# Graph layer: three banks for picked rows and two for the sums, instead of two and three

**Profile.** The page is one execution under the profiler, slowest core; times in us unless marked ns, Lnnn a source line. Parts: engine busy times, 40 slices in busy tenths (PEclk is TensorE's granted clock), DMA queues, the critical chain, the costliest instruction groups (busy, mean ns, idle before and its releaser), DMA issues.

```text
span 506.3 us, 13385 instructions
## 1 busy us (share of the span) xinstructions
PE 454.6 (90%) x4713; PEld 383.2 (76%) x4713; DVE 383.3 (76%) x1289; ACT 299.4 (59%) x443; POOL 341.5 (67%) x336
## 2 busy tenths in 40 slices
PE   1607999999999999999999999999999999999753
PEld 0406888888888888888888888888888778888553
DVE  6604678888888887888788778778778778697665
ACT  4107666666666666667657567567566657564502
POOL 0477777777777777778777778777777777780000
PEclk9956899999999999999999999999999999999955
DMA  5366444343333433342333334224324222000000
GB/s 160 85 89 187 130 119 102 85 123 81 113 95 79 115 73 102 72 117 65 86 82 75 91 65 103 74 56 104 63 55 94 48 58 49 8 7 3 2 2 17
DMA packets 29694, 39.68 MB, mean 78 GB/s; under 512 B 8428, under 2 KB 15095, under 8 KB 29614
## 3 DMA queue, kind: packets, MB, share of 16 engines
q1 hardware_dynamic: 17632, 34.79, 24.3%
q0 software_dynamic: 10400, 2.68, 7.0%
q10 hardware_dynamic: 1582, 1.18, 0.8%
HBM read 37.93 MB, written 0.70 MB: 76 GB/s over the span
## 4 chain that ended last, share of the span: by engine, by line
PE 67%; DVE 15%; issue 7%; DMA 4%; DVEq 3%; SPq 3%; ACT 1%
PE picked L555 27%; PE sums L576 22%; PE hps L536 9%; PE zps L597 7%; DVE acc L851 5%; DVE mx L800 4%; DMA pix<-pick_table 3%; DVE prod L827 2%; SPq L316 2%; DVE hot L787 1%; PE hps L693 1%; PE picked L693 1%; DVEq L843 1%; DVEq L295 1%; DMA prod<-pick_src 1%
## 5 line engine op out<-in xcount | busy, mean ns | idle before, releaser
L388 POOL DMA_INDIRECT mx<-x_table,src_sb x325 | 340.3, 1047 | 114.8 <-issue 98.8
L555 PE MATMUL picked<-pick_hi,hot 128*128 128x208 f16 x918 | 187.2, 258 | 21.2 <-DVE mx L800 17.1
L576 PE MATMUL sums<-prod,hid 128*65 128x80 f32 (+8 forms) x1568 | 190.5, 261 | 0.0
L555 PE MATMUL picked<-pick_lo,hot 128*128 128x208 f16 x918 | 186.2, 257 | 0.0
L800 DVE TENSOR_REDUCE mx<-picked 128x32 f32<-128x416 f32 (+1 forms) x241 | 136.0, 565 | 42.0 <-PE picked L555 40.9
L436 ACT ACTIVATE s_sb<-sums 65x480 f32<-65x480 f32 (+5 forms) x206 | 108.1, 534 | 94.2 <-PE sums L576 90.0
L576 PEld LDWEIGHTS sums<-prod,hid 128*65 128x65 f32 x1568 | 160.7, 139 | 1.6 <-issue 0.6
L555 PEld LDWEIGHTS picked<-pick_hi,hot 128*128 128x128 f16 x918 | 91.2, 99 | 58.6 <-issue 32.8
L851 DVE TENSOR_TENSOR acc<-z_sb,acc 128x4 f32 (+8 forms) x784 | 110.6, 166 | 28.8 <-DVE acc L851 15.0
L827 DVE TENSOR_TENSOR prod<-mx,within 128x512 f32<-128x512 f32 (+8 forms) x98 | 106.0, 1082 | 21.6 <-DMA mx<-x_table,src_sb 14.3
L555 PEld LDWEIGHTS picked<-pick_lo,hot 128*128 128x128 f16 x918 | 91.2, 99 | 2.2 <-issue 0.3
(11 more groups left out here) (89 smaller groups left out, 79.2 us busy)
## 6 DMA issues: line engine op xcount, KB each, us to landing
pix<-pick_table SPq DMA_DIRECT2D x20, 320.0 KB
pix<-pick_table SPq DMA_DIRECT2D x21, 288.0 KB
pix<-pick_table SPq DMA_DIRECT2D x20, 287.5 KB
pix<-pick_table SPq DMA_DIRECT2D x21, 258.8 KB
mx<-x_table,src_sb POOLq DMA_INDIRECT x325
ea<-edge_t SPq DMA_DIRECT2D x48, 66.0 KB
pix<-pick_table SPq DMA_DIRECT2D x6, 256.0 KB
pix<-pick_table SPq DMA_DIRECT2D x6, 230.0 KB
```

The lines of the kernel that those rows point to most:

```text
L388: pool.indirect_dma_start(out=mx[:, n % MXB * TB + t, :], out_offset=None, in_=x_table, in_offset=bass.IndirectOffsetOnAxis(ap=src_sb[:, a ...
L555: last = nc.tensor.matmul(to, hot[n % HOTB][:, c, at:at + P], part[:, c, :, :], start=(c == 0 and part is pick_hi), stop=(c == 1 and part ...
L576: last = nc.tensor.matmul(sums[g % SUMB][0:HX, (t - first) * cols:(t - first + 1) * cols], hid[:, n % HB * TB + t, :], product(n)[:, t, :, ...
```

**Starting point.**

| what | value |
|---|---|
| median of 3 runs | 507.24 us (506.83 to 508.36) |
| profiled execution | 508.1 us |
| its span | 506.3 us |
| mean granted TensorE clock | 0.951 |
| busy: TensorE, VectorE, ScalarE, GpSimd | 454.6, 383.3, 299.4, 341.5 us |
| one reduction of a picked bank, L800 (mean of 241) | 565 ns |
| one copy of a bank of sums, L436 (mean of 206) | 534 ns |

**Reference program.**

```python
h   = relu(layernorm(x))                       # 3125 x 16
hid = silu(edge_attr @ W1 + b1)                # 100000 x 64
We  = (hid @ W2 + b2).reshape(-1, 16, 16)
msg = einsum('ei,eio->eo', h[src], We)
aggr = segment_sum(msg, dst) / maximum(count(dst), 1)
out = layernorm(aggr + h @ root + bias) * ln_w + ln_b
return x + silu(out + h)
```

**Change tried.** One PSUM bank goes from the sums to the picked rows. Bank indices and waits follow: a pick of bank number g waits for the reduction of g - 3 instead of g - 2, and sums in bank number g wait for the copy of g - 2 instead of g - 3. The second part of the bases moves from the third bank of the sums to the first, so VectorE's subtraction that reads it is issued before the loop over the batches instead of in the third slot of it.

```diff
-SUMB = 3
+SUMB = 2
+PICKB = 3
...
-        picked = [ps(f"picked{i}", [P, BANK]) for i in range(2)]
+        picked = [ps(f"picked{i}", [P, BANK]) for i in range(PICKB)]
         sums = [ps(f"sums{i}", [P, BANK]) for i in range(SUMB)]
...
-        base = [sums[1][:, 0:FIRST], sums[2][:, 0:NT - FIRST]]
+        base = [sums[1][:, 0:FIRST], sums[0][:, 0:NT - FIRST]]
...
-                if g >= 2:
-                    pe.wait_ge(s_sel, g - 1)
+                if g >= PICKB:
+                    pe.wait_ge(s_sel, g - PICKB + 1)
...
-                    to = picked[g % 2][:, (t - first) * C * HIGHS:(t - first + 1) * C * HIGHS]
+                    to = picked[g % PICKB][:, (t - first) * C * HIGHS:(t - first + 1) * C * HIGHS]
...
-                if t == first and 1 <= g < SUMB:
+                if t == first and g < SUMB:
 
-                    pe.wait_ge(s_rel, g)
+                    pe.wait_ge(s_rel, 2 - g)
                 if t == first and g >= SUMB:
 
                     pe.wait_ge(s_ev, g - SUMB + 1)
...
             products(0, 1)
+            dve.wait_ge(s_late, 16)
+            dve.wait_ge(s_base, 2)
+            nc.vector.tensor_tensor(rel[:, FIRST:NT], dst_sb[:, FIRST:NT], base[1], ALU.subtract).then_inc(s_rel, 1)
             hots(1)
...
-                    if n == 0 and j == 2:
-                        dve.wait_ge(s_late, 16)
-                        dve.wait_ge(s_base, 2)
-                        nc.vector.tensor_tensor(rel[:, FIRST:NT], dst_sb[:, FIRST:NT], base[1], ALU.subtract).then_inc(s_rel, 1)
```

More of the change, by code:

```diff
@@ L800, in select @@
                 nc.vector.tensor_reduce(mx[:, at + first:at + stop, :],
-                                        picked[g % 2][:, 0:(stop - first) * C * HIGHS].rearrange("p (t c h) -> p t c h", c=C, h=HIGHS),
+                                        picked[g % PICKB][:, 0:(stop - first) * C * HIGHS].rearrange("p (t c h) -> p t c h", c=C, h=HIGHS),
                                         axis=AX.X, op=ALU.max).then_inc(s_sel, 1)
```

**Effect.** The edit saved 0.92% of the run time.

| what | before | changed |
|---|---|---|
| median of 4 runs | 507.8 us (506.83 to 508.73) | 503.06 us (501.72 to 503.87) |
| ratio, 95% interval | | 0.9908 (0.9886 to 0.993) |
| span of the profiled execution | 506.3 us | 501.1 us |

The kernel became faster by 0.9%. The prediction was 502.4 us with a range of 499.5 to 506.5.

A forecast was written before the change was run, and what follows sets the result against it. TensorE was taken to bound the kernel where the change acts. The terms: 507.2 - 6 (waits for the reduction) + 0.7 (two sum banks) + 0.5 (prologue) = 502.4 us, range 499.5 to 506.5.

The forecast's parts named there:

- The size of a wait: TensorE's picks after the sums: each wait for VectorE's reduction costs 0.21 to 0.30 us, 23 cost about 6 us.
- Two banks for the sums: Sums waiting for ScalarE's copy out of their bank: two banks should cost little, 0.7 us allowed in all.
- The prologue: Start of kernel: one more prefilled group gives about 0.5 us, the earlier 0.69 us subtraction takes that back; sum adds 0.5.
- The gathers as a cap: GpSimd's last gather, issued at 456.22 us, lets TensorE come only about 4 us earlier before VectorE waits at the last batch.
- Why the reductions were late: VectorE's queue in the stretch shown: a product of 1.49 us and three folds hold up the reduction.
- Full clock from the fourth slice: TensorE, busy 454.6 of 506.3 us, runs at full clock from the fourth slice to near the end.
- Slower by copies queueing: Copies queue behind ScalarE's 1.1 to 1.4 us hot-row passes; TensorE loses 0.3 us in 49 batches, 516 us; slower 0.10.

**Why the prediction was right.**

The change was forecast to gain about 5 us and gained 4.7. The main cause is shown: TensorE, busy over 90% of the steady part, waited about once a round for VectorE to empty a bank of picked rows; a third bank lets it go on. Two runs bound it. With three banks in place but the wait put back to the distance of two, the time was 508.96 us, the kernel before's 508.32, and the waits for the reduction came back from 2.7 to 8.6 us; with the tighter wait in the first batch alone it stayed at 503.56 us. That the time came so close to the forecast is in part luck: the gain was sized well, one cost was put too low by 0.9 us, and a term of 0.5 us without a source made up for half of that.

- **The size of a wait** was taken not from the idle time that the profile gives to a weight load (9.3 us in all) but from the distance between the start of the sums and the next pick, with a wait and without one: 0.21 to 0.30 us, 23 times, about 6 us. TensorE did gain 6.0 us between sums and the next pick. But count and size were both off and made up for each other: only 16 of the 23 waits held TensorE up, and these cost 0.14 to 0.87 us each. The other seven are a gap in the weight loads of 0.33 us that stands there with any number of banks. The third bank was said to remove all of the waits; two that hold TensorE up remained, and VectorE's lateness still cost 0.47 us.
- **Two banks for the sums** were allowed 0.7 us. This is the term that was mis-sized: in the changed kernel TensorE loses 1.6 us at six places, 0.2 to 0.3 us each, ahead of hidden features. With that wait alone put into the kernel before, the steady part grew by only 0.69 us, since picks that wait for VectorE anyway took in 0.9 us of it. The reason given, that a copy starts soon after its bank closes and takes 0.57 us, held in so far as no wait of sums for a copy shows in the steady part; why the time is lost all the same stays open.
- **The prologue** was forecast as a gain of 0.5 us by one more group of picks made ahead, taken back by VectorE's 0.69 us subtraction of the tile bases, which moves ahead of the second batch; yet the sum adds 0.5 us. No run shows a source for that term. The third batch's first product came 0.57 us earlier in the changed profile, but that product moved by up to 2.9 us between kernels that are alike in the steady part, so neither the gain nor the taking back can be told. The subtraction moved alone changed nothing that can be measured (507.63 beside 508.32 us, ratio 0.999 with an interval across 1).
- **The gathers as a cap** were put at about 4 us of gain, with GpSimd's last issue, at 456.22 us, taken as fixed. It isn't: it came at 453.54 us in the changed kernel and at 448.98 us in a kernel with two picked banks and a block of VectorE left out (below). GpSimd idled about 0.3 us between gathers in all three; the same 325 gathers took 1047, 1038 and 1025 ns in the mean. Why they got shorter wasn't tested. The product that needs the last gather started at 458.56 and 455.60 us, behind a reduction and not after a wait for rows. So there was no cap at 4 us: that product came 8.1 us earlier without one.
- **Why the reductions were late** was given as a product of 1.49 us and three folds ahead of them. That was half of it. Once a round VectorE's sequencer spends 0.72 us on a block with a register load, additions and a branch that is never taken with this input. With that block left out and the banks as before, the kernel took 498.3 us against 507.09, and only one of its picks in the steady part still waited long enough to hold TensorE up: 1.7%, nearly twice what the third bank brought. TensorE's steady part became 6.28 us shorter, against 4.59 us by the third bank, and another 1.7 us were gained at the end. This is the step of the explanation that missed most, though it didn't move the forecast.
- **Full clock from the fourth slice** of the profile was misread. The granted clock reads 6 and 8 tenths in slices four and five and full from the sixth, at 63 us, to near the end. The waits counted lie from 60 us on, so nothing hangs on it.
- **Slower by copies queueing** behind ScalarE's long passes, at 516 us, didn't come: the profile of the changed kernel has two waits of sums for a copy, 0.3 us each, in the last 35 us.

In the Trainium skill, Perfetto Trace Analysis (Identifying Performance Opportunities, Optimization Strategy) says that a gap that repeats on the engine that should be saturated can mean too little PSUM for the next tile. The traces agree, with the waits back when the distance of two is put back; but the runs also show that nearly all of these gaps went when VectorE's queue was shortened instead. The same page (Optimizing Tensor Performance, Matmuls) wants independent groups to rotate through banks so that the emptying of one overlaps the next; here the question was how to share eight banks that were all in use.

**What to carry to other kernels.**

When all PSUM banks are taken, compare the two rotations by the slack of their reuse waits: the one whose wait is seen to end last should get the bank. The other's price can be looked for by tightening its wait alone, with no bank moved, but a wait that is still in the kernel can take in part of it: here 0.69 us showed, and 1.6 us was paid once the other wait was gone. Before buying slack with a bank, look at what stands ahead of the late instruction in its engine's queue, "issue" gaps too: a block with a register load and a branch never taken, booked as no work, cost more than the bank brought back, and with the block gone the extra bank was a loss (500.05 against 498.3 us). Measure small effects between two fixed instructions of the steady part, and take them on the engine that bounds the kernel. And count a wait of the weight loads as lost time only where the matmul behind it starts late.

**What the runs showed of the hardware.**

The steady stretch, from the third batch's first product to the last batch's, repeats far better than the runs: two different kernels with the same limiting waits gave 405.36 us each, and two others 400.07 and 400.12 us, while whole runs of the kernel before spread over 4.6 us (505.81 to 510.42). In the second pair the third batch's product started at 58.49 and at 61.34 us, with 0.05 us between the stretches, so nearly all of the 3.0 us between their spans lay ahead of it. Whether the spread of the runs of one kernel lies there too isn't shown, as each kernel has one profile.

A bank wait can cost TensorE time without being named: 0.32 us came up before hidden features, booked as "issue" and not to ScalarE's copy, when only the wait for that copy was tightened. The reverse occurs too: a weight load can show 0.33 us of waiting for VectorE's reduction while TensorE's matmuls go on without a gap, seven times in each of the two kernels.
